# First attention's first step without fills, batch 1's adapters one a tick, second attention's key and value projections in another order

### What is the reference?

```python
def _L0_attn_a_ref(x, Wq_d, bq_d, W_qk, b_qk, Wkv_d, bkv_d, Wv_u, bv_u, Wo, bo):
    C_q = x @ Wq_d + bq_d                      # 12 latent columns
    C_kv = x @ Wkv_d + bkv_d                   # 4 latent columns
    q = (C_q @ W_qk + b_qk).reshape(b, s, NUM_HEADS, KV_LAT)
    scores = jnp.einsum('bqhd,bkd->bhqk', q, C_kv) / jnp.sqrt(jnp.asarray(KV_LAT, x.dtype))
    attn = jax.nn.softmax(scores, axis=-1)
    V = (C_kv @ Wv_u + bv_u).reshape(b, s, NUM_HEADS, HEAD_DIM)
    out = jnp.einsum('bhqk,bkhd->bqhd', attn, V).reshape(b, s, NUM_HEADS * HEAD_DIM)
    return out @ Wo + bo
...
def _L0_ffn_ref(x, weight, bias, lora_A, lora_B, lora_start_indices):
    y = jnp.einsum('bsd,od->bso', x, weight) + bias
    lo = jnp.einsum('bsr,bor->bso', jnp.einsum('bsd,brd->bsr', x, A), Bw) * LORA_SCALE
    return y + jnp.where(use_lora, lo, jnp.zeros((), dtype=y.dtype))
...
def _L0_attn_b_ref(hidden_states, Wq, Wkr, Wdk, Wupk, Wupv, Wo):
    q = (hidden_states @ Wq.T).reshape(bsz, q_len, N_HEADS, HEAD_DIM).transpose(0, 2, 1, 3)
    k_r0 = hidden_states @ Wkr.T               # rotated part of the keys, 8 key heads
...
    c_kv = hidden_states @ Wdk.T               # latents, 512 columns
    k_c = c_kv @ Wupk.T                        # the part that is not rotated
    v = (c_kv @ Wupv.T).reshape(bsz, q_len, KV_HEADS, HEAD_DIM).transpose(0, 2, 1, 3)
...
x = x + _L0_attn_a_ref(_layernorm(x), ...)
x = x + _L0_ffn_ref(_layernorm(x), ...)
x = x + _L0_attn_b_ref(_layernorm(x), ...)
```

### What does the change do?

Three places change. In the first attention the fills of step 0 are gone. In the linear stage the four adapter products are made one a tick in ticks 0 to 3 into the two `p_turned` banks, and the merges on DVE and the conversions on ACT follow one a tick. In the second attention the rotated keys run one block ahead of the values (R0, R1, V0, R2, V1, ..., R7, V6, V7), N0 and N1 come before V8, and the block list ends with V14, V15; the values of the first group of heads are copied by POOL from the projection's output buffer to where they are used, and no longer read back from DRAM.

```diff
         block = ctx.enter_context(nc.Block(no_gpsimd_drain=True))
         whole = lambda w: w.rearrange("p k o -> p (k o)")
         by_bank = lambda bank: bank[:, :, :].rearrange("p k t -> p (k t)")
-        delta = [y[0][:, :], y[1][:, :], by_bank(second.turned[0]), by_bank(p_turned[0]) if project else None]
+        delta = [by_bank(bank) for bank in p_turned] if project else None
 
         @block.sync
         def _(sp):
...
                     if i < TILES:
                         first.root(act, m, i)
                         first.normalise(act, m, i)
-                    if 2 <= i <= 3:
-                        merged_hi(2 * i - 4)
-                        merged_hi(2 * i - 3)
+                    if 2 <= i <= KT + 1:
+                        merged_hi(i - 2)
             else:
                 for t in range(2):
                     first.root(act, m, t)
...
 
             def merge(k):
                 dve.wait_ge(s_delta, k + 1)
-                dve.tensor_tensor(merged[:, k, :], fw[:, k, :], delta[k], ALU.add).then_inc(s_merged, 1)
+                dve.tensor_tensor(merged[:, k, :], fw[:, k, :], delta[k % 2], ALU.add).then_inc(s_merged, 1)
 
             def add_first(t):
                 dve.wait_ge(s_py, t + 1)
...
                     if i == 0:
                         rest_of_bias()
                         m.wait_pre(dve, 1, filled)
-                    if 1 <= i <= 2:
-                        merge(2 * i - 2)
-                        merge(2 * i - 1)
+                    if 1 <= i <= KT:
+                        merge(i - 1)
                     if i >= 4:
                         second.lo(dve, i - 4, final(m.xnT_lo, i - 4), final(m.xnT_hi, i - 4))
                     if i < TILES:
...
                 pe.matmul(p_y[t % 2][:, :], tokT_lo[:, t, :], m.po_hi[:, :], start=False, stop=True).then_inc(s_py, 1)
 
             def adapters(k):
-                if k == 3:
-                    pe.wait_ge(s_plo, 1)
-                pe.matmul(delta[k], m.gated_a[:, 1, bass.ts(k, P)], m.lora[:, 1, :], start=True, stop=True).then_inc(s_delta, 1)
+                if k < 2:
+                    pe.wait_ge(s_plo, k + 1)
+                else:
+                    pe.wait_ge(s_merged, k - 1)
+                pe.matmul(delta[k % 2], m.gated_a[:, 1, bass.ts(k, P)], m.lora[:, 1, :], start=True, stop=True).then_inc(s_delta, 1)
 
             def linear(t):
                 b = t // QT
-                if t < 2 and project:
-                    pe.wait_ge(s_merged, t + 1)
-                elif t == QT and project:
+                if t == QT and project:
                     pe.wait_ge(s_whi, KT)
                     pe.wait_ge(s_wlo, KT)
                 elif t % QT == 0 and not project:
...
                         project_tokens(i)
                     if 2 <= i <= TILES + 1:
                         linear(i - 2)
-                    if i == 0:
-                        adapters(0)
-                        adapters(1)
                     if 1 <= i <= TILES:
                         first.turn(pe, m, i - 1)
-                    if i == 1:
-                        adapters(2)
-                        adapters(3)
-                    if i == 3:
-                        pe.wait_ge(s_merged, 3)
+                    if i < KT:
+                        adapters(i)
                     if i >= 3:
                         second.turn(pe, m, i - 3)
             else:
...
         s_pv, s_osb, s_recip, s_out = [n.sem(k) for k in ("pv", "osb", "recip", "tokens")]
         block = ctx.enter_context(nc.Block(no_gpsimd_drain=True))
         LOADS = 4
-        WARM_START, WARM, FILLS = 48, (14, 14, 14, 6, 6), 5
+        WARM_START, WARM = 48, (14, 14, 14, 6, 6)
         aux_flat = aux[:, :, :].rearrange("p t q -> p (t q)")
         delta = [by_key[0][:, :], by_key[1][:, :], aux_flat, out[:, :, :].rearrange("p t q -> p (t q)")]
 
...
                         project_queries(step + 1)
                     if step == 0 and g < BATCH:
                         turn_values(g)
-                    if step == 0 and g >= 1:
-                        for _ in range(FILLS):
-                            pe.matmul(by_key[0][:, 0:2 * P], m.ident16[:, :],
-                                      m.mask[:, :, :].rearrange("p e x -> p (e x)"), start=True, stop=True)
                     if step == STEPS and 1 <= g <= 2:
                         merge_bias(2 * g - 2)
                         merge_bias(2 * g - 1)
...
     KV_WEIGHTS = 5
     FILLS = 8
     kinds = [("D", x) for x in range(8)]
-    for x in range(8):
-        kinds += [("R", x), ("V", x)]
-    for x in range(8):
-        kinds += [("N", x), ("V", 8 + x)]
+    kinds += [("R", 0)]
+    for x in range(7):
+        kinds += [("R", x + 1), ("V", x)]
+    kinds += [("V", 7), ("N", 0), ("N", 1)]
+    for x in range(6):
+        kinds += [("V", 8 + x), ("N", 2 + x)]
+    kinds += [("V", 14), ("V", 15)]
     PROJ = {f: at for at, f in enumerate(kinds)}
 
     def head_of(c):
...
         s_vals = [n.sem("vals_even"), n.sem("vals_odd")]
         s_kload = [n.sem("kload0"), n.sem("kload1")]
         s_vload = [n.sem("vload0"), n.sem("vload1")]
+        s_vfirst = n.sem("vfirst")
         s_wq, s_wo, s_wqhi, s_wqlo, s_wohi, s_wolo = [n.sem(k) for k in ("wq", "wo", "wqhi", "wqlo", "wohi", "wolo")]
         s_c, s_e, s_rope, s_qadd, s_qhi, s_qlo, s_x = [n.sem(k) for k in ("c", "e", "rope", "qadd", "qhi", "qlo", "x")]
         s_scores, s_max, s_exp, s_recip, s_scaled, s_turned, s_pv, s_ohi, s_olo = [
...
                 sp.dma_start(wo_in[:, :, :], d["b0_o"][i].rearrange("(k p) o -> p k o", p=P)).then_inc(s_wo, 16)
 
             def load_values(i, b):
-                if i >= 1:
-                    sp.wait_ge(s_pv, TILES * (i - 1) + QT * (b + 1))
+                sp.wait_ge(s_pv, TILES * (i - 1) + QT * (b + 1))
                 for h, part in enumerate((v_hi, v_lo)):
                     sp.dma_start(part[:, b, :, :].bitcast(F32), vals[b * QT:(b + 1) * QT, :, h, bass.ts(i, HD)].rearrange(
                         "t p x -> p t x")).then_inc(s_vload[b], 16)
...
                     store_keys(("R", f[1]))
                 elif f[0] == "N":
                     store_keys(f)
-                if f == ("V", 10):
-                    for stored in s_vals:
-                        sp.wait_ge(stored, 16 * 4)
-                    for b in range(BATCH):
-                        load_values(0, b)
-                elif f == ("V", 12):
+                if f == ("V", 14):
                     for k in range(SLOTS):
                         sp.wait_ge(s_keys[k], stored_until(PART["N", 1])[k])
                     for b in range(BATCH):
...
                 pool.tensor_tensor(wo_lo[:, j, :], wo_in[:, j, :], wo_hi[:, j, :].bitcast(F32),
                                    ALU.subtract).then_inc(s_wolo, 1)
 
+            def first_values(x):
+                b, qt = divmod(x, QT)
+                pool.wait_ge(s_vlo, x + 1)
+                for h, part in enumerate((v_hi, v_lo)):
+                    pool.tensor_copy(part[:, b, qt, :], v_out[:, x % 2, h, 0:HD]).then_inc(s_vfirst, 1)
+
             for f in kinds:
                 if f == ("N", 4):
                     for j in range(G):
...
                         output_weights_lo(0, j)
                 if f[0] == "R":
                     add_key(f)
+                    if f[1] >= 2:
+                        first_values(f[1] - 2)
+                elif f == ("N", 0):
+                    first_values(6)
+                    first_values(7)
 
             def add_rotated(c):
                 pool.wait_ge(s_rope, 2 * c + 2)
...
                 act.wait_ge(s_proj, PROJ["V", x] + 1)
                 if x >= 2:
                     act.wait_ge(s_vals[x % 2], 16 * (x // 2))
+                if 2 <= x < TILES + 2:
+                    act.wait_ge(s_vfirst, 2 * (x - 1))
                 act.activation(v_out[:, x % 2, 0, :], proj[PROJ["V", x] % NB], ACT.Copy).then_inc(s_vhi, 1)
 
             def query_weights_hi(i, j):
...
                     split_weights(3)
                 elif f == ("N", 0):
                     key_lo(("R", 7))
+                    value_lo(6)
                     value_lo(7)
                     split_weights(4)
                 if f[0] == "D":
...
                     rotate_key(f)
                     if f[1] >= 1:
                         key_lo(("R", f[1] - 1))
-                        value_lo(f[1] - 1)
+                    if f[1] >= 2:
+                        value_lo(f[1] - 2)
                 elif f[0] == "N":
                     key_lo(f)
                 elif f[1] >= 8:
...
                 if at >= 1:
                     pe.wait_ge(s_olo, at)
                 if qt == 0:
-                    pe.wait_ge(s_vload[b], 32 * (i + 1))
+                    if i == 0:
+                        pe.wait_ge(s_vfirst, 2 * QT * (b + 1))
+                    else:
+                        pe.wait_ge(s_vload[b], 32 * i)
```

### What did one profiled run look like?

One profiled execution on the slowest core, in us unless ns is written; L12 is line 12 of the kernel. 1 busy time (PEld: TensorE's weight loads), 2 busy tenths in 40 slices (PEclk: granted clock), 3 DMA queues, 4 the chain that ended last, 5 costly groups with the idle time before them and its releaser, 6 DMA issues. The chain is left out here.

```text
span 2192.7 us, 33684 instructions
## 1 busy us (share of the span) xinstructions
PE 2065.5 (94%) x11754; PEld 1481.4 (68%) x11754; DVE 1384.3 (63%) x2491; ACT 1161.9 (53%) x2685; POOL 848.0 (39%) x1027
## 2 busy tenths in 40 slices
PE   8999998989999999999998789999999987999988
PEld 5333356777888888888876667767777665754457
DVE  5888564546666666666655556666666556777756
ACT  4677643255656656656544455555555534345553
POOL 2000110144635545455340245545554421747611
PEclk8999989999999999999999899999999988999999
DMA  3100013751112111121111344334333220743301
GB/s 105 58 1 1 1 58 96 224 179 39 49 39 68 35 53 49 39 68 39 29 40 51 104 99 116 96 97 116 96 92 72 61 68 30 213 90 73 73 25 39
DMA packets 95732, 158.11 MB, mean 72 GB/s; under 512 B 12063, under 2 KB 33567, under 8 KB 93390
## 3 DMA queue, kind: packets, MB, share of 16 engines
q1 hardware_dynamic: 85774, 134.19, 21.7%
q0 software_dynamic: 9792, 21.77, 3.9%
HBM read 90.91 MB, written 31.46 MB: 56 GB/s over the span
## 5 line engine op out<-in xcount | busy, mean ns | idle before, releaser
L2609 POOL TENSOR_TENSOR attn1a_probs<-attn1a_probs,attn1a_recip 128x128 f32<-128x128 f32 (+3 forms) x256 | 178.9, 720 | 234.4 <-DVE attn1a_recip L2792 233.8
L1950 POOL TENSOR_TENSOR attn0b_probs<-attn0b_probs,attn0b_recip 128x128 f32<-128x128 f32 (+3 forms) x256 | 196.1, 787 | 184.3 <-DVE attn0b_recip L2194 184.2
L2663 ACT ACTIVATE attn1a_probs<-attn1a_scores,attn1a_negmax 128x128 f32<-128x128 f32 (+3 forms) x256 | 132.6, 523 | 174.1 <-DVE attn1a_negmax L2778 172.7
L2054 ACT ACTIVATE attn0b_probs<-attn0b_scores,attn0b_negmax 128x128 f32<-128x128 f32 (+3 forms) x256 | 132.7, 523 | 121.7 <-DVE attn0b_negmax L2187 121.1
L1481 DVE TENSOR_REDUCE attn0a_negmax<-attn0a_by_query 128x2 f32<-128x1024 f32 x128 | 152.2, 1218 | 12.9 <-PE attn0a_by_query L1598 12.9
L2778 DVE TENSOR_REDUCE attn1a_negmax<-attn1a_scores 128x2 f32<-128x256 f32 (+3 forms) x128 | 105.5, 824 | 69.0 <-PE attn1a_scores L2983 69.0
L1943 POOL TENSOR_TENSOR attn0b_q_cos<-attn0b_q_cos,attn0b_q_swap 128x512 f32<-128x512 f32 x64 | 84.2, 1316 | 159.8 <-DVE attn0b_q_swap L2176 159.8
L2062 ACT ACTIVATE attn0b_probsT_hi<-attn0b_turned 128x256 fp32r<-128x256 f32 (+3 forms) x128 | 90.1, 704 | 87.1 <-PE attn0b_turned L2338 85.5
L2187 DVE TENSOR_REDUCE attn0b_negmax<-attn0b_scores 128x2 f32<-128x256 f32 (+3 forms) x128 | 104.9, 820 | 46.1 <-PE attn0b_scores L2327 46.1
L2995 PE MATMUL attn1a_turned<-ident_f,attn1a_probs 128*128 128x128 f32 x640 | 116.2, 280 | 8.7 <-DVE attn1a_probsT L2786 7.4
L2173 DVE TENSOR_TENSOR attn0b_q_cos<-attn0b_aux,attn0b_cos_q 128x512 f32<-128x512 f32 x60 | 41.5, 691 | 115.9 <-ACT attn0b_q_swap L2075 115.9
(11 more groups left out here) (564 smaller groups left out, 6140.8 us busy)
## 6 DMA issues: line engine op xcount, KB each, us to landing
pre<-in_b_o SPq DMA_DIRECT2D x16, 1024.0 KB, 5.4
attn1a_qT<-attn1a_stage SPq DMA_DIRECT2D x128, 128.0 KB, 3.2
attn1a_qT<-attn1a_stage SPq DMA_DIRECT2D x64, 256.0 KB, 3.8
attn0b_vals<-attn0b_v_out SPq DMA_DIRECT2D x16, 512.0 KB, 4.7
attn0b_keys<-attn0b_part SPq DMA_DIRECT2D x32, 256.0 KB, 4.3
pre<-in_b_q SPq DMA_DIRECT2D x8, 1024.0 KB, 7.8
attn0b_kT<-attn0b_keys SPq DMA_DIRECT2D x64, 128.0 KB, 2.8
pre<-in_b_kv SPq DMA_DIRECT2D x5, 1024.0 KB, 7.2
```

The source lines that it names most:

```text
L1950: pool.tensor_tensor(x, x, recip[:, r % DEEP, e:e + 1].broadcast_to([P, (qt + 1) * P]), ALU.mult).then_inc(s_scaled, 1)
L2054: act.activation(probs[:, r % DEEP, e, 0:width], scores[r % 2][:, e, 0:width], ACT.Exp, bias=negmax[:, r % 2, e:e + 1], accum_out=sums[:, ...
L2609: pool.tensor_tensor(x, x, recip[:, r % DEEP, e:e + 1].broadcast_to([P, (qt + 1) * P]), ALU.mult).then_inc(s_scaled, 1)
L2663: act.activation(probs[:, r % DEEP, e, 0:width], scores[r % 2][:, e, 0:width], ACT.Exp, bias=negmax[:, r % 2, e:e + 1], accum_out=sums[:, ...
```

### How fast was the old version?

| | |
|---|---|
| time, median of 3 runs | 2189.42 us (2188.14 to 2197.8) |
| the profiled execution | 2194.54 us, its span 2192.7 us |
| busy over the span | PE 94%, PE weight loads 68%, DVE 63%, ACT 53%, POOL 39% |
| first attention's first step, 40 to 53 us | granted clock 0.51 and 0.50; PE busy 12.90 of 13 us |
| linear stage, its first ticks, 285 to 292 us | granted clock 0.50; PE busy 7.00 of 7 us |
| second attention's projections, 420 to 464 us | granted clock 0.97; PE busy 44.00 of 44 us, DMA share 0.93 |

### What happened to the run time?

| | before | changed |
|---|---|---|
| median of 12 runs | 2194.39 us | 2184.53 us |
| lowest and highest | 2186.13, 2210.01 | 2180.3, 2197.78 |
| span of the profiled execution | 2192.7 us | 2182.8 us |

What follows compares the result with a forecast made beforehand. TensorE was taken as the limit over the whole span, but waits or a halved clock as the bound at the three changed places; 3.8 + 2 + 4.7 = 10.5 us gave 2179 us, range 2173 to 2187.

Steps and rivals of the forecast that it cites:

- First attention, step 0: First attention's step 0: without fills DVE, not PE, sets the pace and step 1 starts earlier, 3.8 us gained.
- five gaps of 0.67 us: First attention, step 0: five DVE maxima each wait 0.67 us for PE; without fills these waits go, 3.3 us.
- the wait before the shift: First attention, step 0: a part of DVE's 1.71 us wait goes as well.
- the fills do not hold the clock up: First attention, step 0: the clock was 0.50 even with the fills there.
- the way to slower that was named: Low clock through several first-attention steps without fills, plus late rotated-key stores stalling N0's conversion: 2203 us; slower had chance 0.05.
- Linear stage: Linear stage: two of four half-clock adapter products move behind the first weight product, 2 us net gained.
- What comes back behind the first weight product: Linear stage: two moved adapter products return at about 1 us each, and two merges fall into ticks where DVE is almost full.
- What is gained in front: Linear stage: the first weight product starts about 3.8 us earlier.
- Second attention: Second attention's projections: the fifth weights' split gets 5 us more, removing PE's wait before V8 and the clock's fall, 4.7 us.
- 1.2 taken off: Second attention, block N0: V5's low part comes behind the fourth weights' split on DVE, a loss of 1.2 us.
- Stores that land late: Second attention: late stores of the rotated keys stall N0's conversion, one part of the slower case at 2203 us.
- the copies, forecast at nothing: Second attention: the values' way through DRAM was hidden, so copies on chip bring nothing of themselves.

### Why the prediction came out right, and which step of it did not

The kernel became faster by 0.38% (interval 0.2 to 0.57%), 2194.39 to 2184.53 us. The forecast was 2179 us in a range of 2173 to 2187, from three gains of 3.8, 2 and 4.7 us.

The main cause is two waits on the path that are gone: in the first attention's first step DVE no longer waits for PE's fills, which is worth 3.95 us, and in the second attention PE no longer waits 4.42 us for a weight split, which is worth 3.85 us net. Together they are 7.8 us in the pair of traces, against some 8.3 us measured. This rests on the stages' lengths in eight traces. The times of the single parts are too noisy for it: alone, the fills taken out gave a ratio of 0.9985, the order of the projections 0.9990, the copies on chip 0.9995 and the adapters' placement 1.0024, each to about 0.002 either way. Added up these give 0.06%, less than the whole change's 0.38%.

- First attention, step 0, forecast 3.8 us because DVE would set the pace once PE had no fills: right. The stretch took 18.31 us before and 14.36 us both in the changed kernel and with the fills alone taken out, and DVE's last five maxima stand in 5.74 us without a gap. The sum behind it was counted loosely: it named five gaps of 0.67 us, 3.3 us, and the trace has four, 2.66 us; the wait before the shift gave 0.91 us more, and maxima without gaps follow each other closer. The reason given, that the fills do not hold the clock up, fits three of four executions with fills. In the fourth the clock stayed at 1.00 through step 0, and the step took 13.61 us. So in these traces the fills cost 4 us at half clock and nothing at full clock. Whether they had a part in holding it there is open; all four executions without them fell to half clock in that step. That the clock would then stay low for several steps, the way to slower that was named, did not come: in the pair of traces it was back at full at 57.8 us without the fills, and at 64.1 us with them.
- Linear stage, forecast 2 us because two adapter products at half clock leave the path to the first weight product: this step failed, though the pair of traces seems to bear it out with 1.76 us. With this placement alone the kernel took 2193.66 us, a ratio of 1.0024 (1.0004 to 1.0043), and with it undone in the changed kernel the ratio stayed at 0.9962. Two terms were mis-sized. What comes back behind the first weight product was put at 1.8 us (3.8 gained less 2 net) and is 1.9 to 2.9 us, whichever two traces are compared: from there to the last transpose the stage takes 43.56 to 43.84 us with the old placement and 45.77 to 46.48 with the new one. Two products of 1.05 us each, from their start to the next instruction's, stand there, and a wait of 0.96 us for POOL's last low part, which the forecast had left out. What is gained in front, put at 3.8 us, is 3.33 us where both are at half clock, and was priced from the one trace before. The changed kernel comes into the stage at full clock. There the old placement has its first weight product 9.92 us after the first transpose and waits 0.52 us for ACT ahead of it. The new one had it at 10.43 us, with the clock fallen to half at 5.5 us; at full clock throughout it could have gained 1.0 us at most, by an estimate from when ACT starts on its operand. The 1.76 us of the pair are this: the kernel before was at half clock nearly from the stage's start, 14.19 us to its first weight product, and the old placement at full clock would have gained more, 58.98 us for the stage against the new one's 61.00.
- Second attention, forecast 4.7 us: right in its mechanism, mis-sized by 0.85 us. Its terms, 4.42 for the wait and 1.7 for the clock less 1.2 taken off, make 4.9 us, 0.2 more than it counted. The 4.42 us wait for the split of the fifth weight matrix into high and low parts went, with the fall of the clock to 0.66 behind it; the traces of all four kernels with the old order have this wait and half clock after it or around it, those of the four with the new order neither. Ahead of the first block of keys that are not rotated, 1.22 us came back, where 1.2 had been taken off for the low part of a value block that DVE now makes later. Another 0.71 us came in a later block of keys, where nothing had been taken off. It stands at the end of a chain on ACT: a conversion that waits 7.77 us for the key stores, then eight conversions of the query and output weights, 4.2 us. Stores that land late had been named only as a way to slower. Four executions of the old order took 118.47 to 119.46 us and four of the new one 114.22 to 115.61 us. With the order alone it was 114.22 us, with the values on chip alone 118.47 us: the order does it, and the copies, forecast at nothing, bring nothing.

In sum, 10.5 us were forecast and some 8.3 measured by the ratio, 9.86 by the medians. The linear stage's 2 us are not the change's own, and the 9.9 us between the pair of traces hold 1.76 us of luck with the clock there. That the forecast of 2179 us lies 5.5 us below the measured median is mostly its start: 2189.42 us is the median of 3 runs, where 12 runs gave 2194.39, 5.0 us more.

### What carries over to other kernels?

A gain read from a stretch at half clock holds only for executions in which that stretch is at half clock, so before work is moved it should be priced at both clocks. One trace before and one after cannot tell a change from where the clock happened to fall: 1.76 us seemed to be the gain of a new placement that alone made the kernel no faster. A stage cut in two at the instruction that the move was meant to bring forward showed both terms, what is gained ahead of it and what comes back behind it (1.9 to 2.9 us, whichever two traces were compared). What did hold was to find the engine that sets the pace (five maxima of DVE in 5.74 us) or the one wait that ends last (a weight split behind a long chain on ACT), and to move the chain ahead of it.

### What did the runs show of the hardware?

Stretches of half clock lie at other places in each execution of the same code. Step 0 with its fills took 18.31, 18.32, 17.97 and 13.61 us, the last with the clock at 1.00. The linear stage with the old placement took 58.00, 58.20, 54.63, 53.76 and 53.76 us from first to last transpose, at granted clocks of 0.85, 0.85, 0.94, 1.00 and 1.00. The Trainium skill, "TensorE: Matmul & The Clock Gate", section "What's actually happening", says that the gate goes by how busy PE has been of late, seen through a window that runs freely and is not reset when a kernel starts. The traces agree in so far as the same code has its half clock at other places each time. All that follows the query blocks, the same code in all eight traces but for the counts that a few waits go by, took 1720.8 to 1726.4 us: this 5.6 us scatter is as large as any one gain of this change, which is why single parts cannot be told from nothing by their times alone.

A busy PE did not bring the full clock back for long stretches either, so busy time alone does not tell when it comes: before the change the clock was at 0.50 from 279.1 to 296.1 us with PE busy for all 17.00 us, and from 40.2 to 64.1 us with PE busy for 22.83 of 23.90 us.
